# Four layers over eight pairs of sequences: the third softmax layer moves into the next pair's turn

### What does this kernel compute?

```python
x = L0(x, ctx, mask)      # 32 query heads, 8 key heads of 8; softmax; projection; + x; layer norm
x = L1(x, ctx, mask)      # 16 heads of 8 along channels; softmax gives mean and std of the values;
                          # instance_norm(x) * std + mean
x = L2(x, ctx, mask)      # a = layer_norm(ctx); 16 heads of 16; softmax(Q K^T) V; x + tanh(gate) * (o @ Wo.T)
def step(s, rkvw):        # layer 3, per head, one token after the other
    r_t, k_t, v_t, w_t = rkvw
    a = k_t[:, :, :, None] * v_t[:, :, None, :]
    out = jnp.einsum('bhk,bhkd->bhd', r_t, u * a + s)
    return (a + w_t[:, :, :, None] * s, out)
# ... group norm, gate g, x = x + att * g @ Wo.T, then x + sigmoid(rr) * (relu(xk)**2 @ Wv.T)
```

### What does the change do?

`attention` now ends after the second softmax layer. What followed it (the moments' transposes, the layer norm of the context, the projections and the third softmax layer) is a generator of its own, `tail`, which uses only banks 4 and 5, and banks 6 and 7 for its scores. A turn interleaves `attention(j)` (A), `tail(j - 1)` (G), the rest of `layer3(j - 2)` (M) and the start of `layer3(j - 1)` (L); what L leaves is the next turn's M. There is an eighth turn without A. The tail's projections of keys and values, and then of queries, share one bank per sequence; its exponentials are taken one bank at a time. The second of its score groups, the first in banks 6 and 7, waits for the end of the layer 3 of the pair before, and the first softmax layer's turning of its maxima into banks 4 and 5 waits for the end of the tail. The turned context, input and mask are loaded by DMA from arrays that the host lays out, instead of being turned by TensorE and copied by ScalarE; two copies of VectorE fall away.

```diff
 ORDER = {
-    "pe": "LAAAALALAAALALLALLALAALALAALALLLALLALAALLAALAAALAAAAAALAAAAAALAAALAAAAAAAAAAAAAAALAAAAAAAAAAAALALAALLAAAAAALAAALAAALAAAAAALAAAAAALAALAAAAAAAAAAAAAAA",
-    "act": "AAALALALAAAAALLALAAALLALLALLALAAAAAALLAAAAAAAALALALAAAAALAAAAAAAAAAALAAAALAAAALLAAAAAALAALALAAAAAAAAAAALLAALAAAAAAAAAL",
-    "pool": "LLLALLLLALLLAALALAAALLLLLLLAAALAALAALLAAAAAAAAALAALLAAAAAAAAAALLAAAAAAALLLAAAAA",
-    "dve": "ALLLAAAALLLLAALAAALAALAAAAAAALLLLLALLLAAAAALLALAAAAAAAAAAAAAAAAAAAAAAALAAAAAAAAAALAALLALLAALALALLAALALLALAAAAAAAAAAAAALAAAAALLAA",
+    "pe": "AAGAGMMMAGMGMGAAGMGMGAGAMGMAGGMAGGGAAGGGGGGGGGGGAGGGGGAGMGAALAALAAALLAALLAAAAAAAAAAALALAALALAAAAAAALALAALAAAAAAAAAAALALLAALALALALAAALAAAAAAALALAL",
+    "act": "GLMAGMGAMAGGGMMMMAGAAGGAMAMMGGAAAGGGGGGGGGGGAGGAAAAAALAAAAALAAAAAAAAALAMAALLAAAAAAAAAALLLLLLLAAAAAAAALAALAAALLLAAAAAL",
+    "pool": "AAAAAAAAAAAAAAGMMMMMMLLLLLMLMLAAAAMALLAMMLLALLLLLLLLL",
+    "dve": "AMMMMAGMMGMAMMAGAMMGMMAGGAGGAMMAGGGGGAAAGGAGAGAAAALAALLLLAALAAAALLAAAAAAAAAAAAAAAAAAAAAAAAAAAAAAAAAAAAALLLLLLLLLLAAAAALLLLAL",
...
-        def turns(eng, order, attention, layer3):
+        def turns(eng, order, attention, tail, layer3):
 
             for _ in attention(0, True):
                 pass
             eng.wait_ge(w3_in, 16 * N_WEIGHTS3)
-            for j in range(1, NPAIR):
-                a, b = attention(j, False), layer3(j - 1, False)
+            behind = iter(())
+            for j in range(1, NPAIR + 1):
+                lanes = {"A": attention(j, False) if j < NPAIR else iter(()), "G": tail(j - 1, j == 1),
+                         "M": behind, "L": layer3(j - 1, False)}
                 for step in order:
-                    next(a if step == "A" else b)
-                assert next(a, None) is None and next(b, None) is None
-            for _ in layer3(NPAIR - 1, False):
+                    next(lanes[step], None)
+                behind = lanes.pop("L")
+                assert all(next(one, None) is None for one in lanes.values())
+            for _ in behind:
...
+                sp.dma_start(CXT[:, :, :, :], tv[j]).then_inc(sem["cxt_in"], 16)
+                if j_free is not None:
+                    sp.wait_ge(sem["mask_set"], at(j_free, "mask_set"))
+                sp.dma_start(M0T[:, :, :], mtv[j]).then_inc(sem["m0t_in"], 16)
...
-                pe.wait_ge(sem["c_in"], at(j, "c_in"))
-                pe.wait_ge(sem["x_in"], at(j, "x_in"))
-                for c in BOTH:
-                    turn_two(c, C[:, c, :])
-                    turn_two(c, X[:, c, :], D).then_inc(seq[c]["xc_t"], 1)
-                    yield
-                pe.wait_ge(sem["m0_in"], at(j, "m0_in"))
-                for c in BOTH:
-                    last = pe.transpose(PB[:, 3, D + P * c:D + P * c + P], M0[:, c, :], ID[:, :])
-                last.then_inc(sem["mask_t"], 1)
-                yield
-                for c in BOTH:
-                    pe.wait_ge(seq[c]["xc_sb"], at(j, "xc_sb"))
-                    if c == 1:
-                        pe.wait_ge(sem["mask_sb"], at(j, "mask_sb"))
...
+                pe.wait_ge(sem["cxt_in"], at(j, "cxt_in"))
...
                 if not first:
-                    for c in BOTH:
+                    for c in (1, 0):
                         pe.wait_ge(seq[c]["x3"], at(j - 1, "x3"))
                 turn_maxima(1, lambda c: QN0[:, c, :, :].rearrange("p a b -> p (a b)"))
                 yield
...
+            def tail(j, first):
+                yield
+                pe.wait_ge(seq[1]["o_norm"], at(j, "o_norm"))
+                for c in BOTH:
+                    pe.wait_ge(seq[c]["tail_act"], at(j, "tail_act", TAIL_ACT["std1"]))
+                    for a in range(2):
+                        pe.transpose(PB[:, 4 + c, P * a:P * a + P], MEAN[:, c, a, :], ID[:, :])
+                        last = pe.transpose(PB[:, 4 + c, D + P * a:D + P * a + P], STD[:, c, a, :], ID[:, :])
+                    last.then_inc(seq[c]["tail_pe"], 1)
+                    yield
+                    turn_two(4 + c, CH[:, c, :])
+                    turn_two(4 + c, X2[:, c, :], D).then_inc(seq[c]["tail_pe"], 1)
+                    yield
+                for c in BOTH:
+                    pe.wait_ge(seq[c]["tail_act"], at(j, "tail_act", TAIL_ACT["x2_sb"]))
+                    project(PB[:, 4 + c, :], [CT2[:, c, n, :] for n in range(NC)], [wcol("kv2", n) for n in range(NC)]).then_inc(seq[c]["tail_pe"], 1)
+                    yield
+                for c in BOTH:
+                    pe.wait_ge(seq[c]["tail_act"], at(j, "tail_act", TAIL_ACT["kv_hi"]))
+                    pe.wait_ge(seq[c]["lo2"], at(j, "lo2", 2))
+                    project(PB[:, 4 + c, 0:D], [X2T[:, c, n, :] for n in range(NC)],
+                            [wcol("q2", n) for n in range(NC)]).then_inc(seq[c]["tail_pe"], 1)
+                    yield
+                for c in BOTH:
+                    pe.wait_ge(seq[c]["lo2"], at(j, "lo2"))
+                    turn_packed(4 + c, QN2[:, c, :, :].rearrange("p a b -> p (a b)")).then_inc(seq[c]["tail_pe"], 1)
+                    yield
+                for c in BOTH:
+                    pe.wait_ge(seq[c]["qt2_sb"], at(j, "qt2_sb"))
+                    turn_packed(4 + c, KN2[:, c, :, :].rearrange("p a b -> p (a b)")).then_inc(seq[c]["tail_pe"], 1)
+                    yield
+                for c in BOTH:
+                    pe.wait_ge(seq[c]["qt2_sb"], at(j, "qt2_sb"))
+                    pe.wait_ge(seq[c]["tail_act"], at(j, "tail_act", TAIL_ACT["kt2_sb"]))
+                for m in range(4):
+                    c, tg, bank = m // 2, m % 2, 4 + 2 * (m % 2)
+                    if m == 1 and not first:
+                        pe.wait_ge(sem["tr3"], at(j - 1, "tr3"))
+                        pe.wait_ge(sem["l3_done"], at(j - 1, "l3_done"))
+                    if m >= 2:
+                        pe.wait_ge(sem["max_read2"], at(j, "max_read2", m - 1))
+                            rows_ = slice(64 * r, 64 * r + K2)
+                            last = mm(PB[:, bank + r, P * k:P * k + P], QT2[rows_, c, 4 * tg + k, :], KT2[rows_, c, 4 * tg + k, :], start=True, stop=True)
+                    last.then_inc(sem["scores2"], 1)
+                    yield
+                pe.wait_ge(sem["max_read2"], at(j, "max_read2", MAX_READ2["nm2"]))
+                for c in BOTH:
+                    last = turn_packed(4 + c, QN2[:, c, :, :].rearrange("p a b -> p (a b)"))
+                last.then_inc(sem["scores2"], 1)
+                yield
+
+                def scores(u):
+
+                    c, tg, r = u // 4, u // 2 % 2, u % 2
+                    pe.wait_ge(sem["exp_done2"], at(j, "exp_done2", c + 1))
+                    if u >= 2:
+                        pe.wait_ge(sem["exp_done2"], at(j, "exp_done2", EXP_DONE2["exp"] + u - 1))
+                    rows_ = slice(64 * r, 64 * r + K2 + 2)
+                    for k in range(4):
+                        last = mm(PB[:, 6 + r, P * k:P * k + P], KT2[rows_, c, 4 * tg + k, :], QT2[rows_, c, 4 * tg + k, :], start=True, stop=True)
+                    last.then_inc(sem["scores2"], 1)
+
+                def products(u):
+
+                    c, tg, r = u // 4, u // 2 % 2, u % 2
+                    pe.wait_ge(sem["exp_done2"], at(j, "exp_done2", EXP_DONE2["exp"] + u + 1))
+                    for k in range(4):
+                        last = mm(PB[32 * k:32 * k + 32, 4 + c, D * r + P * tg:D * r + P * tg + P], V2[:, c, 2 * (4 * tg + k) + r, :],
+                                  PROB[:, u, P * k:P * k + P], start=True, stop=True)
+                    last.then_inc(sem["pv_done2"], 1)
+
+                scores(0)
+                scores(1)
+                yield
+                for u in range(8):
+                    if u < 6:
+                        scores(u + 2)
+                    products(u)
+                    yield
+                for c in BOTH:
+                    pe.wait_ge(seq[c]["tail_act"], at(j, "tail_act", TAIL_ACT["o_raw2"]))
+                    for n in range(4):
+                        last = pe.transpose(PB[:, 4 + c, P * n:P * n + P], OTT[:, 4 * c + n, :], ID[:, :])
+                    last.then_inc(seq[c]["tail_pe"], 1)
+                    yield
+                for c in BOTH:
+                    pe.wait_ge(seq[c]["o_norm2"], at(j, "o_norm2"))
+                    turn_two(4 + c, ON[:, c, :]).then_inc(seq[c]["tail_pe"], 1)
+                    yield
+                for c in BOTH:
+                    pe.wait_ge(seq[c]["tail_act"], at(j, "tail_act", TAIL_ACT["ot2_sb"]))
+                    project(PB[:, 4 + c, D:2 * D], [OT[:, c, n, :] for n in range(NC)],
+                            [wcol("o2", n) for n in range(NC)]).then_inc(seq[c]["tail_pe"], 1)
+                    yield
...
-                    pe.wait_ge(sem["tr3"], at(j - 1, "tr3"))
-                    pe.wait_ge(sem["l3_done"], at(j - 1, "l3_done"))
...
+            def tail(j, first):
```

(164 more changed lines are left out.)

210 lines of the change are left out of this document (78 added, 132 removed).

### What did one profiled run look like?

How to read it: one execution, slowest core, us unless ns; L and a number is a source line. 1 busy time by engine, 2 the same in 40 slices (tenths; PEclk the granted TensorE clock), 3 DMA queues, 4 the chain that set the end, 5 groups by cost and what they waited for, 6 DMA issues and landing times. The chain is left out here.

```text
span 1423.1 us, 20449 instructions
## 1 busy us (share of the span) xinstructions
PE 1043.4 (73%) x8419; PEld 614.7 (43%) x8419; DVE 864.7 (61%) x1576; ACT 715.5 (50%) x1002; POOL 221.0 (16%) x316
## 2 busy tenths in 40 slices
PE   3566688587876788677886788767885878867774
PEld 2232454255442554335542554335542455424433
DVE  5373367844785458854677547854678447765353
ACT  2626465364735556175654557265563557445211
POOL 0020013101230012200240012300132002400120
PEclk9567889697786879789795978878796888969676
DMA  5000000000000000000000000000000000000000
GB/s 181 5 10 8 1 5 3 16 1 8 5 10 9 1 9 5 10 9 8 5 10 9 1 8 5 10 9 0 12 1 18 1 9 2 1 0 1 8 0 7
DMA packets 16883, 14.99 MB, mean 11 GB/s; under 512 B 6067, under 2 KB 15763, under 8 KB 16534
## 3 DMA queue, kind: packets, MB, share of 16 engines
q1 hardware_dynamic: 16790, 13.69, 3.1%
HBM read 11.59 MB, written 2.10 MB: 10 GB/s over the span
## 5 line engine op out<-in xcount | busy, mean ns | idle before, releaser
L1265 DVE TENSOR_REDUCE NM<-PB 128x4 f32<-128x1024 f32 (+1 forms) x224 | 259.1, 1221 | 53.4 <-PE PB L488 38.1
L832 ACT ACTIVATE PROB<-PB 128x1024 f32<-128x1024 f32 x224 | 216.5, 1026 | 36.0 <-PE PB L562 27.4
L811 ACT ACTIVATE QT<-PB 128x1024 f16<-128x1024 f16 x48 | 46.5, 1021 | 220.1 <-PE PB L366 220.1
L553 PE MATMUL PB<-KT,QT 25*128 25x256 f16 x512 | 70.2, 374 | 75.9 <-DVE NM L1265 66.3
L1167 POOL TENSOR_TENSOR RSTD<-VE,NHALF 128x2 f32<-128x2 f32 x16 | 11.9, 746 | 689.0 <-DVE VE L1522 689.0
L1189 POOL TENSOR_TENSOR A<-A,RR 128x512 f32<-128x512 f32 x64 | 81.3, 1271 | 234.0 <-DVE A L1592 234.0
L1592 DVE TENSOR_TENSOR_SCAN A<-WS,A 128x512 f32<-128x512 f32 x64 | 103.8, 1621 | 2.2
L366 PE MATMUL PB<-IDH,QN 128*128 128x128 f16 x768 | 66.4, 246 | 48.7 <-DVE QN L1284 42.1
L811 ACT ACTIVATE PB<-M 128x1024 f32<-128x1024 f32 x64 | 65.1, 1025 | 61.7 <-DVE NM L1265 49.2
L570 PE MATMUL PB<-PROB,V 128*32 128x256 f32 x1024 | 87.0, 469 | 10.4 <-DVE EX L1436 9.9
L353 PE MATMUL PB<-A,W 128*128 128x256 f32 (+1 forms) x224 | 79.5, 513 | 3.8 <-DVE T L1560 3.8
(11 more groups left out here) (228 smaller groups left out, 2108.6 us busy)
## 6 DMA issues: line engine op xcount, KB each, us to landing
W<-in_wall SPq DMA_DIRECT2D x1, 2272.0 KB, 11.0
X<-in_x SPq DMA_DIRECT2D x8, 256.0 KB, 2.8
C<-in_ctx_in SPq DMA_DIRECT2D x8, 256.0 KB, 2.8
out_x<-OUT SPq DMA_DIRECT2D x8, 256.0 KB, 2.2
M<-in_mask SPq DMA_DIRECT2D x8, 128.0 KB, 2.1
W<-in_wall SPq DMA_DIRECT2D x1, 1024.0 KB, 7.7
W<-in_wall SPq DMA_DIRECT2D x1, 640.0 KB, 6.0
MXR<-in_mask SPq DMA_DIRECT2D x8, 64.0 KB, 3.2
```

The lines of the kernel that those rows point to most:

```text
L553: last = mm(PB[:, bank + b, D * k:D * k + D], QT[rows_, c, 4 * a + tt, :], KT[rows_, c, tt:8:4, :], start=True, stop=True)
L811: return act.activation(o, a, ACT.Copy, scale=scale)
L832: act.activation(PROB[:, slot:slot + 2, :], PB[:, bank:bank + 2, :], ACT.Exp).then_inc(sem["exp_done"], 1)
L1265: dve.tensor_reduce(dst, PB[:, bank:bank + 2, :].rearrange("p b (h s) -> p b h s", s=width), X_AXIS, ALU.max, negate=True).then_inc(sem["m ...
```

### What were the times without the change?

| | before |
|---|---|
| time, median of 3 runs | 1441.98 us (1434.34 to 1442.04) |
| the profiled execution: time, span | 1425.09 us, 1423.1 us |
| TensorE matmul busy | 1043.4 us (73%) |
| VectorE busy | 864.7 us (61%) |
| ScalarE busy | 715.5 us (50%) |
| GpSimd busy | 221.0 us (16%) |
| granted TensorE clock, mean | 0.803 |

### What was predicted before the run?

A chain, not an engine, was taken to bound the kernel: 133 + 45 + 116 = 294 us outside, plus seven turns of 146 (1022), gives 1316, or 1320 us timed; range 1255 to 1395.

### Did it help?

Change in run time: -3.2%.

The changed kernel takes 1387.98 us (median of 4 runs, 1386.31 to 1392.58) against 1438.16 us before (4 runs, 1429.34 to 1442.04): a ratio of 0.968, 95% interval 0.964 to 0.972. The span of the profiled execution fell from 1423.1 to 1384.5 us.

A forecast was written before the change was run, and what follows sets the result against it.

The forecast's parts named there:

- The step that failed: In each turn, the tail beside the first layer's maxima and the rest of layer 3: 55 us, hence a 143 us cycle.
- 146: Time taken for each of seven turns, in us, above the 143 and at least 138 of its two cycles.
- The part outside the turns: First pair 133 us, last tail 45 alone, last layer 3 116 alone: 294 us in all.
- the 3 us that the DMA was to save at the start: First pair, until 136 us: a DMA takes over the turning, saving some 3 us, hence 133.
- The second cycle: In each turn, layer 3 ends, the tail's maxima to its end follow, then layer 3 again: at least 138 us.
- My 116 plus contention: Layer 3's length within a turn: 116 us alone, more when other work contends with it.
- The way to the other side: Slower case: layer 3 stays stretched at 145 us, 22 behind it: 167 per turn, 1463 us; slower by over 1%: 0.08.

### Why was the prediction wrong?

I forecast 1320 us with 1255 to 1395; it is 1388, inside the range near its slow end. The direction and the idea were right: a chain bounds the kernel, not an engine; the tail now runs beside the next pair's first layer; the turn fell. The gain is 3.2% instead of 8%.

**The main cause.** The time fell because the tail of one pair and the first layer of the next now run side by side: the stretch from the second layer's last products to the first layer's maxima went from 75.0 to 68.1 us in the middle turns compared (76.9 to 68.8 on average), and the other two stretches stayed (20.6 and 21.9 us, 67.3 and 66.9). It fell by only 7 to 8 us because the rest of layer 3 moved into the same stretch. With that rest left out, the stretch is 58.2 us and the turn 146.8 instead of 156.9. One after the other, the three take 32.0 (rest), 46.2 (tail) and 25.5 us (first layer): 104 in all, of which the overlap saves 36.

**The step that failed** is the size of one term. I put the tail beside the first layer's maxima and the rest of layer 3 at 55 us; it took 68. The first turn, which has no rest, took 54.1. So 55 was the price with the first layer alone, and the rest had been given 1 us where it cost 14. I had argued that ScalarE and VectorE would be shared; TensorE, the busiest engine of that stretch (54 of 68 us), stood nowhere in the term.

Part of the 14 us is waiting. Each engine takes its stream in order, so a step of another lane that waits for a third engine holds back the tail's step behind it, though the engine is idle: a square of layer 3 waited for VectorE on ScalarE, 2.8 us of it with the input of the tail's first square root ready behind it. The way to that root, from the copy of the second layer's last products, took 12.5 us instead of 6.7, and 10.9 with the rest left out but layer 3's last sums kept. The Trainium skill, "TensorE: Matmul & The Clock Gate", Part 2, "Step-by-step: what each phase is for", says that matmuls stay in program order and only weight loads are pulled ahead; the trace agrees, with eight turning matmuls whose input was ready at 598.8 us and which began at 601.03, behind sixteen of layer 3, the last two of which waited for GpSimd.

The larger part goes with work. From that root to the end of the copy of the tail's turned keys it took 28.4 us instead of 19.2, and TensorE was busy for 24.6 of them instead of 14.0: the rest's own matmuls stood ahead of the tail's, in part at half of full speed (a granted clock of 0.61 over 8.3 us). With the rest left out these steps took 19.2 us again, at a clock of 1.00. That TensorE's work sets their length, and not VectorE's (19.6 of the 28.4 us, from 11.3), is argued from these busy times, not shown; how much a better order alone could win back stays open.

Seven turns of 155.9 us on average (142.7 the first, 158.2 the six others) instead of 146 are some 70 us, and that is the whole miss of the span (1316 forecast, 1384.5 measured).

**The part outside the turns** was forecast at 294 us and is 137.5 + 60.0 + 95.4 = 293, but by errors that cancel: that the sum closed is luck. Layer 3 alone takes 95 to 97 us, not 116: I had placed the start of that window by multiplying one middle turn by seven, while the turns of the kernel before average 164.8 us, not 161.7. The last tail takes 60.0 us, not 45: the rest of the layer 3 before it runs there as well (with the rest left out it took 50.1). And the first pair needs 137.5 us, not 133: the 3 us that the DMA was to save at the start did not come, and why the first pair became 2.5 us slower stays open.

**The second cycle**, layer 3 to its end and then the tail's maxima: layer 3 takes 130 us beside the other lanes (664.64 to 795.11), and it ended 0.5 us before the tail's turned keys were there. My 116 plus contention came near that, but by luck, since alone it takes 95 to 97. No wait for its end is seen in the trace, and whether it would hold a shorter turn is open.

**The way to the other side** that I named, layer 3 as stretched as before with 22 us behind it, 167 us a turn, came true in half: 130 us instead of 145, with 26.5 behind it.

**What I passed over: the DMA.** I priced the turned inputs at 3 us, once, at the start. By itself in the kernel before, that part earns 0.3%, some 5 us (ratio 0.9966, interval 0.994 to 0.999). With it undone in the changed kernel, the ratio is 0.985 instead of 0.968, 20 us. So more than half of the measured gain in the span (21.6 of 38.6 us) goes with the DMA; less the 5 us that it earns alone, some 17 us of the gain need both parts. With the DMA undone, the turning stood ahead of the tail in the same streams, and the stretch took 71.8 us instead of 68.1.

**Moving the tail forward at two places**, ahead of layer 3 on TensorE and on ScalarE, started the tail's roots 6 us earlier and left the stretch at 68.2 us: the tail then waited on TensorE, behind a step whose input stood behind eight steps of layer 3 on VectorE. This chain goes through four in-order streams, and moving it forward in two of them gained nothing here. Whether the tail first at every place would shorten the stretch was not tried.

### What carries over to other kernels?

When a chain is laid beside others on in-order engines, price it by its length alone plus what stands ahead of its steps in every stream, waits and work both, and leave no engine out: here a tail of 46 us alone made a stretch of 54 us beside one lane and of 68 beside two. A first or last turn that lacks one of the lanes shows the price of that lane in the trace, without an experiment. Small work that moves off a chain is worth little where the next step waits for another lane anyway (5 us), and its full length where a chain without slack stands behind it (20 us).

### What did the runs show of the hardware?

A change of ScalarE's function table took 1.28 us, and the next activation began 0.01 us after it (616.99 + 1.28, then 618.28). The Trainium skill, "ScalarE: Activation LUTs", "What ACT_TABLE_LOAD costs", gives about 1283 ns for the load, which agrees, and a drain of about 1380 ns besides. Here the measurement leaves no room for that drain: the copy ahead of the load ended at 616.97 us, 0.02 us before it. What I had not expected is that leaving work out put such a load onto the chain: the tanh of the part left out had loaded the table that the exponentials need.
